# The last routing of a mixture ahead of all its units, a first chunk of 12 tiles instead of 8, and a preparation block spread over earlier stages

**Trace summary.** How to read it: one execution, slowest core, us unless ns; L and a number is a source line. 1 busy time by engine, 2 the same in 40 slices (tenths; PEclk the granted TensorE clock), 3 DMA queues, 4 the chain that set the end, 5 groups by cost and what they waited for, 6 DMA issues and landing times. The chain is left out here.

```text
span 1108.1 us, 20992 instructions
## 1 busy us (share of the span) xinstructions
PE 952.8 (86%) x6339; PEld 829.4 (75%) x6339; DVE 703.8 (64%) x1858; ACT 659.2 (59%) x2037; POOL 579.7 (52%) x1064
## 2 busy tenths in 40 slices
PE   3899889976943999199999999999999999991797
PEld 2788778865832998178889888988889889971564
DVE  2786776644731555277788878787878877763222
ACT  3898878863431665066677777777677677660111
POOL 3565557661576000565656676666666554443354
PEclk9999999988975999599999999999999999995555
DMA  8700000004423554100000000000000000000332
GB/s 332 257 1 1 1 1 10 13 18 148 155 72 121 186 190 134 56 13 11 11 8 18 20 18 10 19 18 20 18 21 11 11 11 11 11 10 29 88 107 69
DMA packets 43443, 62.69 MB, mean 57 GB/s; under 512 B 8365, under 2 KB 32560, under 8 KB 42694
## 3 DMA queue, kind: packets, MB, share of 16 engines
q1 hardware_dynamic: 35156, 46.35, 12.5%
q0 software_dynamic: 6880, 14.73, 4.0%
q10 hardware_dynamic: 1298, 0.27, 0.1%
HBM read 25.63 MB, written 24.09 MB: 45 GB/s over the span
## 5 line engine op out<-in xcount | busy, mean ns | idle before, releaser
L1567 POOL TENSOR_TENSOR turned_w<-turned_w,c_recip 128x512 f32<-128x512 f32 x128 | 133.2, 1041 | 165.2 <-DVE c_recip L1427 140.9
L1379 ACT ACTIVATE turned_w<-c_ps_s,c_neg_max 128x128 f32<-128x128 f32 x512 | 182.0, 382 | 7.2 <-DVE c_neg_max L1432 7.2
L1366 ACT ACTIVATE c_y_h<-c_ps_y 128x512 fp32r<-128x512 f32 x128 | 76.6, 599 | 145.5 <-PE c_ps_y L60 145.0
L1255 PE MATMUL c_ps_s<-c_kv_t,c_q_t 128*128 128x128 f32 x1024 | 134.9, 274 | 0.7 <-DVE c_q_t L1446 0.7
L1437 DVE TENSOR_TENSOR c_y_l<-c_ps_y,c_y_h 128x512 fp32r<-128x512 f32 x128 | 88.2, 689 | 65.7 <-ACT c_y_h L1366 65.6
L1255 PEld LDWEIGHTS c_ps_s<-c_kv_t,c_q_t 128*128 128x128 f32 x1024 | 124.7, 191 | 0.9 <-DVE c_q_t L1446 0.9
L1379 ACT ACTIVATION_READ_ACCUMULATOR turned_w<-c_ps_s,c_neg_max 128x1 f32 x512 | 114.1, 223 | 0.0
L1446 DVE COPY c_q_t<-c_ps_q 128x512 f32<-128x512 f32 x128 | 88.2, 690 | 19.0 <-PE c_ps_q L60 14.7
L1432 DVE TENSOR_REDUCE c_neg_max<-c_ps_s 128x4 f32<-128x512 f32 x128 | 86.7, 677 | 5.9 <-PE c_ps_s L1258 5.6
L820 POOL TENSOR_TENSOR a_normed<-a_probs,a_recip 128x768 f32<-128x768 f32 x32 | 47.4, 1481 | 78.9 <-DVE a_recip L736 78.7
L275 POOL DMA_INDIRECT sorted_rows<-xa,place x64 | 62.9, 982 | 47.1 <-DVE past L261 29.0
(11 more groups left out here) (325 smaller groups left out, 2709.3 us busy)
## 6 DMA issues: line engine op xcount, KB each, us to landing
b_own_up<-up_w SPq DMA_DIRECT2D x46, 256.0 KB, 2.4
b_staged<-sorted_rows SPq DMA_DIRECT2D x46, 128.0 KB, 2.3
moe_dram<-b_made SPq DMA_DIRECT2D x46, 128.0 KB, 2.2
d_staged<-sorted_rows SPq DMA_DIRECT2D x39, 129.0 KB, 2.1
sorted_rows<-zero_rows SPq DMA_DIRECT2D x1, 3968.0 KB, 21.5
up_w<-in_L_ffn_w_up SPq DMA_DIRECT2D x1, 2048.0 KB, 14.1
sorted_rows<-zero_rows SPq DMA_DIRECT2D x1, 1920.0 KB, 12.2
xa<-in_x SPq DMA_DIRECT2D x1, 1536.0 KB, 6.5
```

The costliest lines, as they stand in the source:

```text
L1255: nc.tensor.matmul(bank[:, i], q_t[:, b, h:h + 2].rearrange("p h s -> p (h s)"), kv_t[par ^ flip][:, b], start=i == 0, stop=False, skip_gr ...
L1366: nc.scalar.activation(y_h[:, HH * half:HH * (half + 1), b * SEQ:(b + 1) * SEQ], ps_y[:].rearrange("p (h s) -> p h s", h=HH), ACT.Copy).th ...
L1379: last = nc.scalar.activation(probs[us % 2][:, i], ps_s[us % 2][:, i], ACT.Exp, bias=neg_max[us % 2][:, i:i + 1], accum_out=sums[us % 2][: ...
L1567: nc.gpsimd.tensor_tensor(normed[u1 % 2], probs[u1 % 2], recip[u1 % 2][:].unsqueeze(2).broadcast_to([P, 4, KEYS]), ALU.mult).then_inc(norm ...
```

**Timings so far.**

- median of 3 runs: 1115.04 us (1114.84 to 1117.25)
- the profiled execution's time: 1109.81 us
- its span: 1108.1 us, mean granted TensorE clock 0.907
- busy over the span: PE 952.8 us (86%), DVE 703.8 (64%), ACT 659.2 (59%), POOL 579.7 (52%)

**Computes.**

```python
def reference(x, ctx, mask, g_xattn, g_ffn, ...):          # x, ctx: (64, 64, 128) f32
    x = x + tanh(g_xattn[0]) * L0_xattn(layernorm(x), ctx, ctx)   # 16 heads of 8, block-causal (chunks of 32)
    x = x + tanh(g_ffn[0])   * L0_ffn(layernorm(x))               # first mixture
    x = x + tanh(g_xattn[1]) * L1_xattn(ctx, layernorm(x), mask)  # second attention, 16 heads of 64, keys = ctx and x
    x = x + tanh(g_ffn[1])   * L1_ffn(layernorm(x))               # second mixture: 8 experts, top 1
    return x

def L0_ffn(x):
    xn = rms_norm(x, scale)
    s, idx = top_k(xn @ w_router.T, 2)                # 8 experts, 2 for each token
    u, gate = split(xn @ w_up[idx].T)                 # 2 x 256 columns
    return sum(softmax(s) * ((u * silu(gate)) @ w_down[idx].T)) + x
```

**Change tried.** Chunk 0 has 12 tiles and 19 units, chunk 1 20 tiles and 27 units. Chunk 0's counting moves two groups later in the first attention; 16 of its 24 sorting DMAs are issued there and the other 8 at the start of the mixture. The last quad and all of chunk 1's routing now stand ahead of the unit loop on PE, ACT and DVE. The block between mixture and second attention is gone: its constants are built in the set-up, its loads and guard rows are issued in the first attention, its mask bias stands in `products`, and its normalisation of the first rows, with the combining it needs, stands in the mixture. The m and n weights move to another place in SBUF.

```diff
-CHUNK_TILES = ((0, 8), (8, NT))
+CHUNK_TILES = ((0, 12), (12, NT))
...
+EARLY_ROWS = 16
...
+                nc.gpsimd.memset(v.guard[:], 0.0).then_inc(v.guard_built, 1)
+                nc.gpsimd.memset(v.sort.one_row[:], 1.0)
+                for e in range(E):
+                    nc.gpsimd.memset(v.sort.base[:, e:e + 1], float(e * PITCH + P))
+                nc.gpsimd.iota(v.sort.token[:], [[P, NT]], base=0, channel_multiplier=1, allow_small_or_imprecise_dtypes=True)
+                norm_constants(nc, v.a1, v.a1.scratch_tile, LN_EPS)
...
+                sp.dma_start(v.mask_u8[:], io["mask_BxS2_bk0"].rearrange("(a b) s -> a (b s)", a=1)).then_inc(v.mask_loaded, 16)
+                sp.dma_start(v.sort.b_row[:], io["L1_ffn_expert_b"].rearrange("(a e) d -> a (e d)", a=1)).then_inc(v.sort.bias_loaded, 16)
+                sp.wait_ge(v.guard_built, 1)
+                for e in range(E):
+                    sp.dma_start(v.sort.dram[e * PITCH:e * PITCH + P, :], v.guard[:]).then_inc(v.sort.guarded, 16)
+                sp.wait_ge(v.sort.guarded, 16 * E)
+                sp.wait_ge(v.sort.bias_loaded, 16)
+                sp.wait_ge(v.mask_loaded, 16)
+                sp.wait_ge(v.weights3_loaded, 48)
...
-            COUNT_STEP = 7
+            COUNT_STEP = 9
...
-                routed_at = {(7, 0): range(0, 12), (7, 1): range(12, 16), (8, 0): range(17, 22), (8, 1): range(22, 27), (9, 0): range(27, 34)}
+                routed_at = {(9, 0): range(0, 12), (9, 1): range(12, 16), (10, 0): range(17, 22), (10, 1): range(22, 27), (11, 0): range(27, 34)}
...
-                        half = 2 * (g - 9) + k - 1
+                        half = 2 * (g - 11) + k - 1
                         if half == 0:
                             pool.wait_ge(v.route, 30)
                             pool.wait_ge(v.sorted0_cleared[0], 16)
-                        if 0 <= half < HALVES:
-                            for i in range(half * SCATTERS // HALVES, (half + 1) * SCATTERS // HALVES):
+                        if half >= 0:
+                            for i in range(half * EARLY_ROWS // HALVES, (half + 1) * EARLY_ROWS // HALVES):
                                 scatter_row(nc, v, 0, i)
 
-                SCATTERS, HALVES = 2 * (CHUNK_TILES[0][1] - CHUNK_TILES[0][0]), 2 * (NG - 9)
+                HALVES = 2 * (NG - 11) + 1
...
                         gates(u + 2)
                     if inside(u + 3):
                         cols[u + 3] = pe.value_load(v.down_col[0:1, u + 3:u + 4], min_val=0, max_val=(E - 1) * HID)
-                    if u == 0:
-                        turn_quad(nc, pe, v, LAST, ps_w)
-                    if u == 1:
-                        score_quad(nc, pe, v, LAST, ps_w)
                     if inside(u):
                         down(u)
                         del cols[u]
                     if inside(u + 2):
                         values(u + 2)
-                    if u == 2:
-                        count_choices(nc, pe, v, 1, ps_w)
 
                 def products():
                     pe.wait_ge(v.weights2_loaded, 112)
...
                         last.then_inc(product_done, 1)
                     pe.wait_ge(low_done, PRODUCTS)
 
+                turn_quad(nc, pe, v, LAST, ps_w)
+                score_quad(nc, pe, v, LAST, ps_w)
+                count_choices(nc, pe, v, 1, ps_w)
                 each_unit(step, products)
 
             @block.scalar
...
                         if u >= 0:
                             act.wait_ge(gated_done, u + 1)
                         nc.scalar.activation(tanh_t[u % 2][:], ps_g[u % 2][:], ACT.Tanh, scale=0.5).then_inc(tanh_done, 1)
-                    if u == -1:
-                        normalise_quad(nc, act, v, LAST)
-                    if u == 0:
-                        copy_quad(nc, act, v, LAST, ps_w)
-                    if u == 2:
-                        gap_exp(nc, act, v, 1)
                     if inside(u):
                         act.wait_ge(down_done, u + 1)
                         if u >= SLOTS:
...
                 def products():
                     for r in range(PRODUCTS):
                         act.wait_ge(product_done, r + 1)
-                        high = (v.m_h, v.n_h)[r // 4][:, heads_of(r)]
+                        high = (v.a1.m_h, v.a1.n_h)[r // 4][:, heads_of(r)]
                         nc.scalar.activation(high, product_banks[r % 4].rearrange("p (i d) -> p i d", i=4), ACT.Copy,
                                              scale=float(HD1) ** -0.5 if r < 4 else 1.0).then_inc(high_done, 1)
 
                 FIRST_BASE = 8
+                normalise_quad(nc, act, v, LAST)
+                copy_quad(nc, act, v, LAST, ps_w)
+                gap_exp(nc, act, v, 1)
                 act.wait_ge(v.lat_ready, 1)
                 each_unit(step, products)
 
...
                         if inside(u):
                             dve.wait_ge(down_done, u + 1)
                         nc.vector.tensor_tensor(hidden[u % 2][:], gated[u % 2][:], ps_u[u % 2][:], ALU.mult).then_inc(hidden_done, 1)
-                    if u == 1:
-                        keep_scores(nc, dve, v, LAST, ps_w)
-                        for i in range(16):
-                            route_step(nc, dve, v, 1, i)
-                    if u == 2:
-                        for i in range(16, ROUTE0):
-                            route_step(nc, dve, v, 1, i, ps_w)
                     if inside(u) and u - FIRST_STATS in range(NT):
                         nc.vector.bn_stats(v.ctx_stat6[:, u - FIRST_STATS, :], v.cx[:, u - FIRST_STATS, :])
+                    if u - COMBINE_AT in range(3) and inside(u):
+                        if u == COMBINE_AT:
+                            dve.wait_ge(based, GT)
+                        combine(nc, dve, v, 0, u - COMBINE_AT)
 
                 def products():
+                    nc.vector.tensor_scalar(v.a1.mask_bias[:], v.mask_u8[:].rearrange("a (b s) -> a b s", b=BATCH), -1.0, 3e38, ALU.add, ALU.mult)
                     for r in range(PRODUCTS):
                         dve.wait_ge(high_done, r + 1)
-                        high, low = ((v.m_h, v.m_l), (v.n_h, v.n_l))[r // 4]
+                        high, low = ((v.a1.m_h, v.a1.m_l), (v.a1.n_h, v.a1.n_l))[r // 4]
                         nc.vector.scalar_tensor_tensor(low[:, heads_of(r)], product_banks[r % 4].rearrange("p (i d) -> p i d", i=4),
                                                        float(HD1) ** -0.5 if r < 4 else 1.0, high[:, heads_of(r)].bitcast(F32),
                                                        ALU.mult, ALU.subtract).then_inc(low_done, 1)
 
-                FIRST_STATS = 4
+                FIRST_STATS, COMBINE_AT = 4, FIRST_UNIT[1] + 8
                 dve.wait_ge(v.quad_normed, QUADS)
                 nc.vector.tensor_scalar(lat_shift[:], v.shifts[:, 0], v.tgate[:, 2:3], None, ALU.mult)
                 nc.vector.tensor_scalar(lat_scale[:], v.scales[:, 0], v.tgate[:, 2:3], 1.0, ALU.mult, ALU.add).then_inc(v.lat_ready, 1)
+                keep_scores(nc, dve, v, LAST, ps_w)
+                for i in range(ROUTE0):
+                    route_step(nc, dve, v, 1, i, ps_w)
                 each_unit(step, products)
-                dve.wait_ge(based, NT)
-                for part in range(3):
-                    combine(nc, dve, v, 0, part)
 
             @block.gpsimd
             def _(pool):
                 for i in range(QUAD_STEPS):
                     quad_norm_step(nc, pool, v, LAST, i)
+                for k in range(EARLY_ROWS, 2 * (CHUNK_TILES[0][1] - CHUNK_TILES[0][0])):
+                    scatter_row(nc, v, 0, k)
                 pool.wait_ge(v.sorted0_cleared[1], 16)
                 pool.wait_ge(v.route, ROUTE0 + 30)
                 for k in range(2 * (CHUNK_TILES[1][1] - CHUNK_TILES[1][0])):
...
                 for g in range(2):
                     for k in range(4):
                         fetch(nc, v, g, k)
...
-def attention1_weights(nc, v, w, io, last_stage):
-    with ExitStack() as ctx:
-        sem = lambda name: ctx.enter_context(nc.semaphore(name))
-        sb = lambda name, shape, dt=F32: ctx.enter_context(nc.sbuf_tensor(name, shape, dt))
-        zeroed, guard_built = sem("norm_constants"), sem("guard_built")
-        guard = sb("cw_guard", [P, ROW])
-        mask_u8, mask_loaded = sb("cw_mask_u8", [1, BATCH * SEQ], mybir.dt.uint8), sem("mask_loaded")
-        with nc.Block() as block:
-            @block.sync
-            def _(sp):
-                sp.dma_start(mask_u8[:], io["mask_BxS2_bk0"].rearrange("(a b) s -> a (b s)", a=1)).then_inc(mask_loaded, 16)
-                sp.dma_start(last_stage.b_row[:], io["L1_ffn_expert_b"].rearrange("(a e) d -> a (e d)", a=1)).then_inc(last_stage.bias_loaded, 16)
-                sp.wait_ge(guard_built, 1)
-                for e in range(E):
-                    sp.dma_start(last_stage.dram[e * PITCH:e * PITCH + P, :], guard[:]).then_inc(last_stage.guarded, 16)
```

(71 more changed lines are left out.)

**Forecast.** The prediction took POOL's sorting DMAs, not PE, to bound the kernel where the change acts; 28 us from the units and 16 from the preparation block, less perhaps 2, made about 42 us, hence 1073 us, range 1064 to 1085.

**After the run.** Change in run time: -3.9%.

The changed kernel takes 1071.72 us, the median of 4 runs (1069.24 to 1075.18), against 1114.94 us before: 0.9613 of it, 95% interval 0.9578 to 0.9648. It is faster by 43 us. The profiled execution has a span of 1067.5 us for 1108.1, 40.6 less, with nearly the same work: PE is busy 949.4 us for 952.8. What went is idle time, and the slices of the page show where.

What follows compares the result with a forecast made beforehand.

Steps and rivals of the forecast that it cites:

- POOL's sorting DMAs bound the mixture, not PE: Between the first mixture's chunks: chunk 1's 48 DMAs go one every 1.26 us while PE stands idle 33.83 us.
- The preparation block costs 16 us: Between mixture and second attention: a stall of about 16 us, 444.97 to 460.83, goes with the block.
- The units begin near 270, end with the products at 334, and chunk 1 ends at 415, 28 us gained: First mixture: chunk 0's 19 units begin near 270 instead of 255; 27 more end near 415 against 442.8, 28 us gained.
- the 3.0 us per unit: Mixture units: each takes 3.0 us, the rate of chunk 1 before the change (92.9 us for 31).
- The path from the last quad's norm to the scores: Routing ahead of the units: 5 us allowed from 255.5 to the scores.
- from scores to places: Chunk 1's routing: about 10 us for 12.9, without unit work inside and with 20 tiles for 24; places at about 271.
- Less perhaps 2 for the block's edge and for the larger routing in the attention: Deduction of perhaps 2 us from the block's 16, for code and stores at its edge and larger routing in first attention.
- The rest should not move: Kernel outside the named terms: no change in time expected.
- The strongest way to the other side: First attention's last groups stretch; late units and slow second-attention entry eat the rest: near 1118 us; chance of slower 0.02.

**Why the prediction was right, and which terms were off.**

The forecast was 1073 us with a range of 1064 to 1085, and the kernel took 1071.72 (1114.94 before). The main cause is the one named: PE stood idle 33.83 us between the two chunks of the first mixture, waiting for POOL's sorting DMAs, and 20.94 us between the mixture and the second attention, most of it on a preparation block; both waits went. In the span, 24.4 us came from the units' earlier end and 15.8 from the block's edge. The 24.4 are a net: the wait of 33.83 is gone and the units with the products between the chunks take 10.3 us less beside it (143.8 for 154.1), as the last quad and the routing no longer stand inside them (154.5 with these put back inside); for that, the first unit begins 19.8 us later. The steps of the prediction, shortened:

- "POOL's sorting DMAs bound the mixture, not PE": shown. With the first chunk put back to 8 tiles alone the kernel took 1086.07 us and PE stood idle 22.0 us between the chunks; with the routing put back inside the units alone it took 1092.41 us with 13.7 us of idle time there and 22.6 at the mixture's start; with both put back 1099.55 us and 35.2 us; the changed kernel beside it 1070.93 us and none (the preparation block was away in all four). The last sorting DMA now leaves POOL 14.2 us before PE is ready for chunk 1.
- The two parts need each other. From the start of the mixture to the end of its last unit, the larger chunk alone saves 6.7 us (194.6 to 187.9), the routing ahead alone 12.1 (to 182.5), both 30.1 (to 164.5). The larger chunk alone shortens POOL's row of DMAs by 8, but also delays the units by 15.8 us, and with them the routing inside them; the routing ahead alone leaves 15 units as cover for 48 DMAs. Together the routing and the late DMAs run side by side, so that their delay is paid once (units 16.9 us later), and 19 units cover 40 DMAs. So the two worths do not add up: 6.7 and 12.1 make 18.8, not 30.1. The prediction summed the joint effect and did not say this.
- The rate of the DMAs is POOL's. They went one in 1.26 us, 0.97 of it POOL's own, whatever else the DMA engines had to do: the DMA share was 0.62 beside the units of the changed kernel, and 0.23 where all but POOL stood still in the kernel with 8 tiles. The Trainium skill's "DMA: Bandwidth & Descriptors" says in "SWDGE vs HWDGE vs iDMA" that software on GpSimd computes the descriptors of such DMAs; this agrees with the trace, as far as POOL's intervals show it. The Trainium skill's "Perfetto Trace Analysis" adds, in "DMA Instruction — SWDGE (GPSIMD)", that the profile's interval ends when the descriptors are written and not when the data has landed; the trace agrees: in the kernel with 8 tiles the last interval ended at 338.40 and the load that needs the rows was issued at 339.75.
- "The preparation block costs 16 us": right. With it put back alone the kernel took 1089.58 us, and the way from the last unit's end to the second attention's first transpose grew from 5.09 to 21.25 us. The cost is the chain of POOL's normalising, guard rows, stores and the block's end, not the entry into the attention, which took 2.9 us in both.
- "The units begin near 270, end with the products at 334, and chunk 1 ends at 415, 28 us gained": this is the term that was off. They began at 274.64, chunk 1 at 339.84, and it ended at 418.42: 24.4 us. Of the 4.6 us at the first unit, 2.84 stand ahead of the mixture: it began at 253.96 for 251.12, as POOL's sorting DMAs inside the attention, 16 as before but packed into fewer and later groups, ended at 251.71 instead of 248.48, and POOL's next instruction stood 2.25 us behind them. Counted from DVE's last instruction of the attention, POOL's first step in the mixture came 2.62 us later (2.05 in a second profile of the same kernel), before 0.31, so about 2 of the 2.84 are POOL's; with 8 tiles and the routing inside the units, but the DMAs packed as in the changed kernel, it came 2.60 us later, so neither the larger chunk nor the moved routing does it.
- Of the same term, further: the other 2 us before the first unit are the way from the last late DMA's end on POOL (268.60) to the first turn, 6.0 us where the forecast allowed 4. The units of chunk 0 with the products took 65.2 us for 64. Against this, chunk 1's 27 units took 78.6 us for 81: the 3.0 us per unit had been read from a chunk that began behind the long wait (granted clock 0.97 over it, now 1.00), and a unit now took 2.9. The path from the last quad's norm to the scores took 5.5 us for 5, and from scores to places 10.7 for 10.
- "Less perhaps 2 for the block's edge and for the larger routing in the attention": at the edge 15.8 of the 15.9 us came that the block was long (444.97 to 460.83), and nothing was lost; in the attention the 2 us above were lost, to denser DMAs, which the prediction named only in its way to the other side. In sum 42 us were forecast, 40.6 came in the span of the profiled pair and 43.2 between the medians. The misses partly cancel, so that 1073 lies within 2 us of the measured time is in part luck.
- "The rest should not move": right: from the second attention's first transpose to the end 644.0 us for 644.4, with the m and n weights in their new place.
- "The strongest way to the other side", a stretched attention that eats the gain: its mechanism was there, at about 2 us; the entry into the second attention was not slow. With all 24 DMAs of chunk 0 in the attention POOL left it another 3.3 us later, counted from DVE's last instruction there, and the time stayed (1068.11 us, 0.9608 of before, where the changed kernel has 0.9613).

What stays open: how much of the new low place at the mixture's start (from 250 to 270 us PE is busy 4.47 us of 20, at a granted clock of 0.50) could be hidden; no run tried to route the last quad inside the attention. The later counting of chunk 0, and with it the later start of its sorting DMAs, stayed in every run, so what undoing it alone would give is not shown.

**What to carry to other kernels.**

Where a stage waits for a row of small DMAs from one engine, write down two chains, the issuer's and the worker's, from the same start; moving the start of one and the cover of the other were worth most together here, and each alone left the same chain last. A block of its own between two stages cost its chain of work in full here: what it does belongs into stages in which its engines are idle. Work moved forward into a busy stage can make an engine off the path the last to leave it, so read every engine's last instruction at the stage's end, not only the busy ones'.

**What the runs showed that was not expected.**

The same changed kernel began its mixture at 253.96 us in one profiled execution and at 256.91 in another (spans 1067.5 and 1070.6 us), with granted TensorE clocks of 0.97 and 0.94 from 60 to 150 us and of 0.93 and 0.90 from 150 to 250. In the profile with the block put back the mixture began at 259.36, with a clock of 0.96 from 20 to 60 us where the changed kernel had 1.00. So single spans of two kernels can differ by some us ahead of the mixture, which is why the kernels with parts put back were compared from the mixture's start. Counted so, the last unit ended after 191.7 us in the kernel before and after 164.5 and 165.5 in the two profiles of the changed one: 26 to 27 us less.

After PE's idle wait in the kernel with 8 tiles the granted clock was 0.50 (1.2 GHz), and four gate matmuls took 1.91 us; with the clock back at 1.00 the same four took 1.03 us. Here the wait cost a little more than its length.
